# Graph layer with experts: row-strip spreads, and a slot list in place of a token scatter

**Profiler page.** How to read it: one execution, slowest core, us unless ns; L and a number is a source line. 1 busy time by engine, 2 the same in 40 slices (tenths; PEclk the granted TensorE clock), 3 DMA queues, 4 the chain that set the end, 5 groups by cost and what they waited for, 6 DMA issues and landing times. The chain is left out here.

```text
span 3319.8 us, 43565 instructions
## 1 busy us (share of the span) xinstructions
PE 2404.4 (72%) x8792; PEld 890.3 (27%) x8792; DVE 2225.2 (67%) x4418; ACT 1311.8 (40%) x1843; POOL 1847.8 (56%) x1949
## 2 busy tenths in 40 slices
PE   2994777777777877766676766666759808999980
PEld 1441111111111211111111111111117705576650
DVE  4895889998998888868888888666746631010108
ACT  1652444444444444434444444444425501212115
POOL 2624666666666676767777777777744360000006
PEclk7996677667667676787888888878769958999995
DMA  6657888888888898879999999999952241212105
GB/s 168 207 177 218 263 258 262 270 254 265 264 265 255 263 272 252 274 241 294 291 290 292 289 290 291 292 292 291 290 168 78 63 120 58 81 65 92 52 31 149
DMA packets 308207, 712.69 MB, mean 215 GB/s; under 512 B 76729, under 2 KB 151667, under 8 KB 305722
## 3 DMA queue, kind: packets, MB, share of 16 engines
q0 software_dynamic: 145120, 502.25, 48.0%
q1 hardware_dynamic: 143498, 203.56, 21.4%
q10 hardware_dynamic: 19526, 6.16, 0.8%
HBM read 617.52 MB, written 94.14 MB: 214 GB/s over the span
## 5 line engine op out<-in xcount | busy, mean ns | idle before, releaser
L791 POOL DMA_INDIRECT gb<-gtab,gidx x1616 | 1553.1, 961 | 641.3 <-issue 486.3
L1027 ACT ACTIVATE gb<-gb 128x1024 f32<-128x1024 f32 x808 | 854.0, 1057 | 1213.2 <-DVE gb L866 1183.2
L866 DVE TENSOR_TENSOR gb<-gb,p_bc 128x1024 f32<-128x1024 f32 x808 | 947.9, 1214 | 227.1 <-DMA gb<-gtab,gidx 218.5
L1095 PE MATMUL p_bc<-win,hotT 96*128 96x512 bf16 x1616 | 624.8, 490 | 461.6 <-DVE gb L866 421.1
L1107 PE MATMUL p_win<-gb,edge_hot 128*32 128x512 f32 x3232 | 596.2, 820 | 86.4 <-ACT gb L1027 78.4
L1095 PEld LDWEIGHTS p_bc<-win,hotT 96*128 96x128 bf16 x1616 | 115.5, 104 | 1077.2 <-DVE gb L866 980.0
L875 DVE SCALAR_TENSOR_TENSOR equal<-gb,p_op 128x512 bf16<-128x512 int16 x404 | 273.2, 676 | 0.0
L1734 POOL DMA_DIRECT2D ybuf<-y x8 | 4.4, 546 | 474.0 <-DVE y L1778 474.0
L1748 ACT ACTIVATE hT<-p_hid,b1c 128x512 f32<-128x512 f32 x128 | 88.0, 687 | 448.4 <-PE p_hid L1807 448.4
L1819 PE MATMUL p_y<-w,hT 128*128 128x256 f32 x1024 | 222.4, 379 | 0.8 <-ACT hT L1748 0.8
L1807 PE MATMUL p_hid<-tokT,w 128*128 128x512 f32 x512 | 221.1, 592 | 0.9 <-DVE tokT L1770 0.9
(11 more groups left out here) (250 smaller groups left out, 2411.0 us busy)
## 6 DMA issues: line engine op xcount, KB each, us to landing
win<-wtab SPq DMA_DIRECT2D x404, 96.0 KB
rows<-relrows SPq DMA_DIRECT2D x101, 384.0 KB
gb<-gtab,gidx POOLq DMA_INDIRECT x1616, 5.8
msum<-wres SPq DMA_DIRECT2D x388, 64.0 KB
wtab<-ws SPq DMA_DIRECT2D x50, 336.0 KB
w<-in_L_ffn_w SPq DMA_DIRECT2D x16, 1024.0 KB, 9.5
gtab<-gs SPq DMA_DIRECT2D x50, 224.0 KB
nparts<-msum SPq DMA_DIRECT2D x50, 224.0 KB
```

The source lines that it names most:

```text
L791: pool.indirect_dma_start(gb[:, c, s, :], None, tabs.gather, bass.IndirectOffsetOnAxis(gidx[:, b, s, c:c + 1], 0)).then_inc(s_g[c], 16)
L866: V.tensor_tensor(gb[:, c, u, 0:2 * D], gb[:, c, u, 0:2 * D], p_bc[:, u, :], ALU.add).then_inc(s_add, 1)
L1027: S.activation(gb[:, c, u, 0:2 * D], gb[:, c, u, 0:2 * D], ACT.Relu).then_inc(s_relu, 1)
L1095: last = T.matmul(p_bc[:, u, :], hotT[:, b, at:at + 128], win[:, b, u, :], start=True, stop=True)
```

**Timings so far.**

| what | before |
|---|---|
| median of the timed runs | 3319.58 us |
| profiled execution, its span | 3321.48 us, 3319.8 us |
| busy PE, DVE, ACT, POOL | 2404.4, 2225.2, 1311.8, 1847.8 us |
| DVE busy, 2800 to 3200 us | 39.4 us of 400 |
| PE busy, 2800 to 3200 us | 394.1 us of 400, granted clock 1.00 |
| PE clock granted, 250 to 2340 us | 0.74 |
| POOL busy, 250 to 2340 us | 1473.5 us of 2090 |
| DMA share, 250 to 2340 us | 0.89, 272 GB/s |

**Task.**

```python
xn = _layernorm(x)
# graph part, for two directions: sum over the edges of relu(msg_in[a] + msg_out[b])
msg_vect = relu(msg_in[rows] + msg_out[cols])
zeros_like(msg_out).at[rows].add(msg_vect)
h = relu(xn @ Wr + br + msgs @ Wo + bo)
x = x + h + linear_attention(xn)
...
# experts: 8 of them, top 1, capacity C = 977, h = _layernorm(x)
logits = h @ gate_w + gate_b
probs = softmax(logits); idx = argmax(probs); prb = probs[idx]
pos = rank of the token among those of its expert
kept = pos < C
buf[idx, pos] = h   (dropped where not kept)
hmid = relu(buf @ w1 + b1)
ybuf = hmid @ w2 + b2
y = nan_to_num(ybuf[idx, pos] * (prb * kept), nan=0, posinf=1e4, neginf=-1e4)
x = x + y
```

**Change tried.** In `edges`, the four windows stand in four strips of 32 partitions instead of four column blocks of 96 partitions; the spread takes the three bf16 parts one after the other and accumulates them. The blanking of `buf` goes. `nodes` writes each row and its normalised row to a table `ntab` and the row to the output; it loads the first two experts' weights. `route` makes, for every slot, the number of its token and its gate by one-hot matmuls. `experts` gathers its rows from the table, scales, clamps and adds, and scatters to the output; `finish` goes. The core of the diff:

```diff
-                    sp.dma_start(win[:, b, s, :],
-                                 tabs.window[bass.ds(firsts[s], W), :, :].rearrange("r k d -> (r k) d")
+                    sp.dma_start(win[s * W:(s + 1) * W, b, :, :], tabs.window[bass.ds(firsts[s], W), :, :]
                                  ).then_inc(s_win[b], 16)
                 if past(i, 1):
                     sp.wait_ge(s_hotT, i)
                     sp.sem_inc(s_turn)
-                sp.dma_start(rows[:, :], tabs.rel[bass.ds(WQ * i, WQ), :, :].rearrange("q s e -> (q s e)")
-                             .unsqueeze(0).to_broadcast([3 * W, WQ * NS * 128])).then_inc(s_rows, 16)
-
-            def blank(i):
-                for k in range(2):
-                    sp.dma_start(buf[bass.ds(2 * BR * i + BR * k, BR), :].rearrange("r (h d) -> (r h) d", h=2),
-                                 nil[:, :]).then_inc(s_buf, 16)
+                for s in range(NS):
+                    sp.dma_start(rows[s * W:(s + 1) * W, :],
+                                 tabs.rel[bass.ds(WQ * i + s * NQ, WQ), :].rearrange("q e -> (q e)").unsqueeze(0)
+                                 .to_broadcast([W, WQ * 128])).then_inc(s_rows, 16)
...
             def spreader(i, b):
-                dve.wait_ge(s_rows, 16 * i + 16)
+                dve.wait_ge(s_rows, 64 * i + 64)
                 if past(i, 2):
                     dve.wait_ge(s_exp, 8 * i - 8)
-                V.tensor_scalar(hotT[:, b, :], rows[:, :], ix.third[0:3 * W, :], None, ALU.is_equal
+                V.tensor_scalar(hotT[:, b, :], rows[:, :], ix.strip[:, :], None, ALU.is_equal
                                 ).then_inc(s_hotT, 1)
...
             def spread(i, j, b, c):
                 q = WQ * i + c
-                for r in range(2):
-                    if c == 0 and r == 0:
-                        pe.wait_ge(s_hotT, i + 1)
-                        pe.wait_ge(s_win[b], 64 * j + 64)
-                    if c or past(i, 1):
-                        pe.wait_ge(s_add, 2 * q - 1 + r)
-                    for u in (2 * r, 2 * r + 1):
-                        at = (c * NS + u) * 128
-                        last = T.matmul(p_bc[:, u, :], hotT[:, b, at:at + 128], win[:, b, u, :], start=True, stop=True)
-                    last.then_inc(s_exp, 1)
+                if c == 0:
+                    pe.wait_ge(s_hotT, i + 1)
+                    pe.wait_ge(s_win[b], 64 * j + 64)
+                if c or past(i, 1):
+                    pe.wait_ge(s_add, 2 * q)
+                for k in range(3):
+                    for u in range(NS):
+                        strip = slice(u * W, (u + 1) * W)
+                        last = T.matmul(p_bc[:, u, :], hotT[strip, b, c * 128:(c + 1) * 128], win[strip, b, k, :],
+                                        start=(k == 0), stop=(k == 2))
+                        if k == 2 and u % 2:
+                            last.then_inc(s_exp, 1)
 
...
-            def load(t, c):
-                if again(t, 4):
-                    sp.wait_ge(s_mT, t - 3)
-                for r in SPLIT:
-                    sp.dma_start(part[r, c:c + 1, :], rows[r, bass.ds(t, 1), :]).then_inc(s_ld[c], 16)
-            pipeline(sp, load, TT, 0, TT - 1, 0, 4)
+            def step(s, c):
+                if live(s):
+                    if again(s, 4):
+                        sp.wait_ge(s_mT, s - 3)
+                    for r in SPLIT:
+                        sp.dma_start(part[r, c:c + 1, :], rows[r, bass.ds(s, 1), :]).then_inc(s_ld[c], 16)
+                if isinstance(s, int) and s in (4, 5):
+                    ex.load(sp, s - 4, s - 4)
+                t = s - 4
+                if live(t):
+                    sp.wait_ge(s_ln, 4 * t + 4)
+                    for r in SPLIT:
+                        sp.dma_start(rows_n[r, bass.ds(t, 1), :], xr[r, c:c + 1, :, :].rearrange("p o k d -> p o (k d)")
+                                     ).then_inc(s_st[c], 16)
+                        sp.dma_start(rows_o[r, bass.ds(t, 1), :], xr[r, c:c + 1, 1, :]).then_inc(s_st[c], 16)
+            sp.dma_start(ex.b1r[:, :], a["L0_ffn_b1"].rearrange("e (f p) -> (e f) p", p=128)).then_inc(ex.s_b1, 16)
+            pipeline(sp, step, TT, 0, TT + 3, 4, 4)
+            for c in range(4):
+                sp.wait_ge(s_st[c], 64 * ((TT - c + 3) // 4))
...
-            link(V.tensor_tensor(gate_p[0:P, :], top, kept, ALU.mult))
 
             link(V.tensor_tensor(dest[0:P, :], base, pos, ALU.add))
-            link(V.scalar_tensor_tensor(dest[0:P, :], dest[0:P, :], -1.0, junk[0:P, :], ALU.add, ALU.subtract))
-            link(V.tensor_tensor(dest[0:P, :], dest[0:P, :], kept, ALU.mult))
-            link(V.tensor_tensor(dest[0:P, :], dest[0:P, :], junk[0:P, :], ALU.add))
-            link(V.tensor_scalar(pos, pos, float(C), -1.0, ALU.min, ALU.add))
-            link(V.tensor_tensor(slot_g[0:P, :], base, pos, ALU.add))
-
...
-            def stage(t, c):
-                if again(t, 4):
-                    dve.wait_ge(s_sc[c], 4 * (t - c))
-                V.tensor_copy(dslot[0:P, c:c + 1], dest[0:P, bass.ds(t, 1)]).then_inc(s_slot, 1)
-                V.tensor_copy(rowst[0:P, c:c + 1, :], keep[0:P, bass.ds(t, 1), :]).then_inc(s_stage, 1)
-            pipeline(dve, stage, TT, 0, TT - 1, 0, 4)
-
-        @block.gpsimd
-        def _(pool):
-            def scatter(t, c):
-                pool.wait_ge(s_slot, t + 1)
-                pool.wait_ge(s_stage, t + 1)
-                pool.sem_inc(s_turn)
-                pool.indirect_dma_start(buf, bass.IndirectOffsetOnAxis(dslot[0:P, c:c + 1], 0),
-                                        rowst[0:P, c, :], None).then_inc(s_sc[c], 16)
-            pipeline(pool, scatter, TT, 0, TT - 1, 0, 4)
-            for c in range(4):
...
+            for g in range(PARTS):
+                ts = slice(g * EACH, (g + 1) * EACH)
+
+                def each(v, n):
+                    return v.unsqueeze(2).to_broadcast([P, EACH, n])
+                link(V.tensor_tensor(hi_hot[0:P, ts, :], iota_i[0:P, 0:NBLK].unsqueeze(1).to_broadcast([P, EACH, NBLK]),
+                                     each(dest_i[0:P, 2, ts], NBLK), ALU.is_equal))
+                V.tensor_tensor(lo_hot[0:P, ts, :], iota_i[0:P, :].unsqueeze(1).to_broadcast([P, EACH, 128]),
+                                each(dest_i[0:P, 1, ts], 128), ALU.is_equal).then_inc(s_val, 1)
+                V.tensor_tensor(value[0:P, ts, 0, :], hi_hot[0:P, ts, :], each(ids[0:P, ts], NBLK), ALU.mult
+                                ).then_inc(s_val, 1)
+                V.tensor_tensor(value[0:P, ts, 1, :], hi_hot[0:P, ts, :], each(top[:, ts], NBLK), ALU.mult
+                                ).then_inc(s_val, 1)
+            dve.wait_ge(s_list, 1)
+            V.tensor_copy(slots.gate[:, :], p_list[:, NBLK:2 * NBLK]).then_inc(s_val, 1)
+            link(V.tensor_copy(listed[:, :], p_list[:, 0:NBLK]))
+            V.tensor_scalar(slots.row[:, :], listed[:, :], -1.0, 0.0, ALU.add, ALU.max).then_inc(s_val, 1)
+            link(V.tensor_scalar(empty[:, :], listed[:, :], 0.0, 1.0e5, ALU.is_equal, ALU.mult))
+            V.scalar_tensor_tensor(slots.out[:, :], empty[:, :], -1.0, listed[:, :], ALU.add, ALU.add).then_inc(s_val, 1)
...
+            for g in range(PARTS):
+                pe.wait_ge(s_val, 3 * g + 3)
+                for t in range(g * EACH, (g + 1) * EACH):
+                    last = nc.tensor.matmul(p_list[:, 0:2 * NBLK], lo_hot[0:P, t, :],
+                                            value[0:P, t, :, :].rearrange("p v n -> p (v n)"),
+                                            start=(t == 0), stop=(t == TT - 1))
+            last.then_inc(s_list, 1)
...
+            def gather(e):
+                if e >= 2:
+                    pool.wait_ge(s_T, 4 * (e - 1))
+                    pool.wait_ge(s_fin, K * (e - 1))
+                for j in range(J):
+                    pool.indirect_dma_start(tok[:, e % 2, j, :], None, ntab,
+                                            bass.IndirectOffsetOnAxis(slots.row[:, J * e + j:J * e + j + 1], 0)
+                                            ).then_inc(s_tok[e % 2], 16)
+
+            gather(0)
+            gather(1)
+            for e in range(NE):
+                for k in range(K):
+                    pool.wait_ge(s_fin, K * e + k + 1)
+                    for j in (2 * k, 2 * k + 1):
+                        pool.indirect_dma_start(out, bass.IndirectOffsetOnAxis(slots.out[:, J * e + j:J * e + j + 1], 0),
+                                                y[:, j, :], None, bounds_check=N - 1, oob_is_err=False
+                                                ).then_inc(s_st, 16)
+                if e + 2 < NE:
+                    gather(e + 2)
+            pool.wait_ge(s_st, 16 * J * NE)
...
+                act.wait_ge(s_gate, e + 1)
+                for k in range(K + 1):
+                    if k < K:
+                        for j in (2 * k, 2 * k + 1):
```

(132 more changed lines are left out.)

214 lines of the change are left out of this document (55 added, 159 removed).

**Predicted.** Row gathers on GpSimd were taken to pace the edge loop, with VectorE holding it back a little in the earlier two thirds. 3320 - 30 - 45 + 10 - 87, with some rounding, gave 3165 us; predicted 3160, range 3100 to 3220.

**Outcome.** Faster: a run takes 4.5% less time than it did.

The changed kernel takes 3169.99 us (median of four runs, 3164.82 to 3171.4) against 3318.58 us of the kernel before on the same chip: ratio 0.9546, 95% interval 0.953 to 0.9563, or 149 us less. The profiled execution of after, the shortest of its four, has a span of 3163.1 us against 3319.8 us, 156.7 us less. To see where those lie, the two executions are cut at the same events (so cut, the edge loop ends at 2461.8 us in the kernel before): the first gather of the edge loop, its last scatter of sums by GpSimd, the first instruction that writes `dest` (a token's slot), the first up-projection matmul, the start of the last addition that takes a result from `p_y` (the experts' output in PSUM), and the end.

A forecast was written before the change was run, and what follows sets the result against it.

The forecast's parts named there:

- The two largest terms: Between last expert and kernel's end, 87 us off; between nodes and experts, token scatter replaced, 45 us off.
- The end: Behind the last expert: 100 us of gathering, scaling and clamping goes, vector work moves under matmuls, 12 us remain; 87 off.
- The token scatter: Between nodes and experts: 80 us stretch goes; fifteen comparisons and products, 50 matmuls, eight gathers take 40 us; 45 off.
- The edge loop: One-hot over 96x2048 becomes 128x512, saving about 0.5 us in each of some sixty windows, 30 us.
- The long stretch in which VectorE was to hold the loop back: Earlier two thirds of the edge loop: VectorE holds it back a little, so the smaller one-hot saves time there.
- GpSimd's gather cadence: Edge loop: row gathers pace the work, four need some 5.1 us; smaller row loads and missing blanking do not relieve it.
- The row strips: Edge loop's spread: four matmuls of 96 rows become twelve of 32; TensorE time about equal if strips run side by side.
- the other side: Strips do not overlap: spread some 4 us more in each of 404 steps, half exposed; 3600 us; slower given 0.05.
- The node loop: Stores and weight loads in the node loop give back 10 us.
- The experts: Shorter up-projections (977 instead of 1024 columns) and ScalarE's later start on each expert about cancel.

**Why the prediction was right, and where its terms were off.**

Forecast were 3160 us (3100 to 3220), for a kernel that came down from 3319; measured were 3170. The main cause is the place of per-row transfers: those that stood alone behind the last expert now lie under the experts' matmuls, and with them went 83 of the 157 us by which the profiled executions differ. Another 46 us came between the slots and the experts, 21 in the edge loop.

The sum was 30 us in the edge loop, 45 us for the token scatter, 87 us at the end, and 10 us given back in the node loop, 152 us in all (it gives 3168 us; the forecast went by 3165 and 3160). The two largest terms were right in size and in mechanism. The others were off, and that the total is so near is partly luck: the edge loop gave 9 us less and the end 4 us less than their terms, the node loop 9 and the experts 7 us more.

**The end (the main cause).** The step was: the stretch of gathering, scaling and clamping behind the last expert goes, its work moves under the experts' matmuls, and about 12 us remain. It fell from 98.2 to 15.6 us, 83 us in place of 87. That this is a matter of place is shown: with all 64 output scatters put behind the last expert and nothing else added, that stretch was 97.2 us again and the kernel took 3244.69 us. GpSimd issued these one every 1.29 us: eight of them are 10 us and fit beside an expert of 57 us, 64 in a row at the end are 82 us. Leaving out the clamp, on the other hand, shortened the end by only 4.8 us and the experts by 1.0 us.

**The token scatter.** The step was: 50 scatters between nodes and experts go, wide comparisons, 50 small matmuls and eight gathers come, 45 us less. From the first slot to the first up-projection it was 91.0 us and is 45.3, 45.7 us less. In the trace after, the comparisons and products (twenty, where the step counted fifteen) take from 2647.6 to 2666.3 us with the list's matmuls under them, the list is there at 2669 us, and the first matmul on gathered rows starts at 2687.2 us:

```profile
2647.61 0.83 DVE L1648 TENSOR_TENSOR keep<-iota_r,dest_i 125x640 f32<-125x640 int32 x1
...
2668.94 0.23 DVE L1657 COPY slot_gate<-p_list 128x64 f32<-128x64 f32 x1 [2.59 <-PE p_list L1593]
...
2670.92 0.99 POOL L1755 DMA_INDIRECT keep<-ntab,slot_row  x1 [38.41 <-POOLq L1543]
...
2687.17 3.64 PE L1869 MATMUL p_t<-ident,keep 128*128 128x128 f32 x16 [16.72 <-DMA keep<-ntab,slot_row]
```

This was read from the two traces; no run took it alone.

**The edge loop.** The step was: a one-hot of 512 columns in place of 2048 saves 0.5 us in each of some sixty windows, 30 us (a window is here one of the loop's 101 turns). The loop lost 21.2 us, and with the old loop put back in the new kernel it took 2185.1 us in place of 2166.9 and the kernel 3183.83 us in place of 3169.99, so the loop's new layout gives about 20. But only part of it came by that way. The starts of the 101 one-hot comparisons, one a window, give the loop in pieces (us; the last column has the runs with the spread's order changed, without the clamp, with the scatters last, and with the narrow comparison made twice; the last of these has the 1019.6, the others 1016.2 to 1018.4):

| from comparison to comparison | before | old loop put back | after | other runs of the new loop |
|---|---|---|---|---|
| 1st to 5th | 98.6 | 96.6 | 92.0 | 90.9 to 92.7 |
| 5th to 51st | 1024.2 | 1021.6 | 1018.4 | 1016.2 to 1019.6 |
| 51st to 55th | 93.6 | 93.4 | 89.4 | 89.1 to 89.6 |
| 55th to 101st | 926.4 | 928.9 | 923.9 | 921.1 to 923.6 |

The long stretch in which VectorE was to hold the loop back (46 windows) gave 5.8 us, 0.13 us a window. The step that failed is that 0.5 us less of VectorE work shortens a window by 0.5 us. The comparison itself fell by 0.40 us, from 0.75 to 0.35, and 0.25 us of that became a wait. These are the waits of VectorE after the change, 600 to 1200 us (total, times, longest):

```profile
DVE hs L901 <- ACT sq L1035: 24.9, 27, 0.9
DVE hs L896 <- PE p_kv L1115: 19.2, 15, 3.0
...
DVE hs L905 <- ACT hs L1038: 6.8, 27, 0.3
```

The last is new: the wide comparison had stood between the moment ScalarE was given its square root and the reciprocal of it, and covered ScalarE's time. With the narrow comparison made twice that wait is gone again, but the stretch took 1019.6 us, 1 to 3 us more than in the other runs of the new loop: how much of the 5.8 us is VectorE's, and how much the shorter spread's, stays open.

The other gains came where the prediction had not looked: 6.6 us in the first windows and 4.2 us around the fold in the middle, where the sums of the first half become weights for the second. At the start the first projection's weights are loaded behind the row loads, and VectorE's longest wait for that projection fell from 9.3 to 5.2 us with row loads of 128 KB in place of 384 (with the old loop put back it is 9.1). Of the 6.6 us, 2.0 are there with the old loop put back too. Around the fold, waits for loads and for what needs them became shorter, those of VectorE for the product with newly loaded weights and for gathered rows. The first two rows are of the kernel before, the others of after (51st to 55th comparison in both):

```profile
DVE cen L945 <- PE p_kv L1141: 9.6, 1, 9.6
DVE gb L866 <- DMA gb<-gtab,gidx: 9.0, 3, 3.5
...
DVE cen L930 <- PE p_kv L1128: 8.2, 1, 8.2
DVE gb L851 <- DMA gb<-gtab,gidx: 6.5, 5, 2.1
...
DVE gb L851 <- PE p_bc L1080: 0.8, 2, 0.4
```

That the smaller row loads shorten them is argued; no run changed these loads alone. The add's wait for the spread is no source of this gain: it is 0.8 us now, and there was none before. In the timeline of after the add starts 1.5 us behind the spread's start:

```profile
1439.02 1.47 PE L1080 MATMUL p_bc<-win,hotT 32*128 32x512 bf16 x12 [3.21 <-DVE gb L851]
...
1440.52 2.35 DVE L851 TENSOR_TENSOR gb<-gb,p_bc 128x1024 f32<-128x1024 f32 x2 [0.35 <-PE p_bc L1080]
```

In the last part GpSimd's gather cadence rules, as the prediction said: 556 gathers in 700 us before, 558 after (1700 to 2400 us), although the transfers carry 274 GB/s in place of 290.

**The row strips.** The step was: if four strips run side by side, TensorE's time stays about equal; if not, 3600 us. They do, and the time fell, from 624.8 to 429.7 us for the whole kernel, 1.55 to 1.06 us a step (one of 404). With all twelve matmuls on one strip the kernel took 4091.2 us: the other side was real, and its price was a wrong sum. Some 4 us more in each of 404 steps, half of them exposed, are 800 us and not 400, so by its own terms it came to some 3970 us and not 3600. In that run the spread took 4.51 us a step, 3.4 more than on four strips, and 2.3 of these showed (921 us over 404 steps), because TensorE, busy 386 of 400 us, then paced the loop.

**The node loop.** The step was: stores and weight loads give back 10 us. Nodes and routing took 0.9 us more, so nothing to speak of was given back. TensorE paces that loop (a stretch of 100 us in it, after: busy time of TensorE, its weight loads, VectorE, ScalarE and GpSimd, granted clock, DMA share, GB/s):

```profile
2500.00:2600.00 100.00, 92.38 (x546) 76.71 (x544) 66.53 (x212) 37.09 (x91) 43.06 (x61) 1.00 0.64 194
```

It was busy 92.66 of 100 us before; the transfers rose from 78 to 194 GB/s and ended no wait of note.

**The experts.** The step was: shorter up-projections and ScalarE's later start cancel. Experts took 7.0 us less. The matmuls of 977 in place of 1024 columns took 211.1 us in place of 221.1, and no wait of TensorE for ScalarE's later start is in the trace. What was partly given back is another wait: the gathers for the expert after next stand behind the scatters on GpSimd, and TensorE's transposes waited for them (TensorE's waits, 2690 to 3150 us):

```profile
PE p_t L1869 <- DMA keep<-ntab,slot_row: 4.4, 4, 1.6
```

With the scatters at the end that wait was gone, and the experts took 454.5 us, 1.3 less.

**What to carry to other kernels.**

A stretch at the end that one engine paces with many small transfers is best looked at for its place: the same 64 scatters cost about 1 us under matmuls and 82 us behind them. Where an engine is 85% busy and paces nothing alone, as VectorE in this loop (341 of 400 us), a saving on it can end in a wait for the next engine's answer (here 0.25 of 0.40 us); look which short wait the removed work had covered. Matmuls with a small contraction (32 rows here) are worth laying out in different strips of partitions, and the price of not doing so is read from one run with all of them in one strip.

**What was not expected of the hardware.**

- The order of the twelve matmuls did not matter: three neighbours on one strip or four on four, the add behind them started 1.52 and 1.50 us after the spread began. With three neighbours on one strip they still started in groups of four within 34 ns, so not in the order of the program.
- With one strip TensorE was busy 386 of 400 us and yet its granted clock was 0.62, lower than in the changed kernel in the same stretch (279 of 400 us busy, 0.71), between the levels of 1.2 and 2.4 GHz. In the experts of the changed kernel, at 294 of 300 us, it was 1.00. The runs do not tell why.
